# The second attention's pipeline in another order: projections, transposes and masks regrouped

**Profiler page.** How to read it: one execution, slowest core, us unless ns; L and a number is a source line. 1 busy time by engine, 2 the same in 40 slices (tenths; PEclk the granted TensorE clock), 3 DMA queues, 4 the chain that set the end, 5 groups by cost and what they waited for, 6 DMA issues and landing times. The chain is left out here.

```text
span 1646.8 us, 32509 instructions
## 1 busy us (share of the span) xinstructions
PE 1327.1 (81%) x11238; PEld 1090.1 (66%) x11238; DVE 1130.1 (69%) x2479; ACT 714.1 (43%) x1339; POOL 609.0 (37%) x383
## 2 busy tenths in 40 slices
PE   2998998957776887762688888888887899899986
PEld 2887777846665554432266666666676888888886
DVE  7999993656665359891678787877764645555556
ACT  3656665623332236552344444444434333343432
POOL 0000000243331039991576767676742441111110
PEclk9999999979997798986799999999996999999999
DMA  5243240000000212338113131313111338999985
GB/s 207 103 154 146 109 166 0 1 0 2 0 0 19 88 44 87 129 115 178 67 66 123 62 122 61 122 61 122 65 59 55 152 135 312 355 391 398 399 317 164
DMA packets 62612, 212.18 MB, mean 129 GB/s; under 512 B 13072, under 2 KB 40560, under 8 KB 47184
## 3 DMA queue, kind: packets, MB, share of 16 engines
q1 hardware_dynamic: 59136, 201.92, 33.6%
q0 software_dynamic: 3408, 9.38, 1.5%
HBM read 174.49 MB, written 36.78 MB: 128 GB/s over the span
## 5 line engine op out<-in xcount | busy, mean ns | idle before, releaser
L1779 PE MATMUL b_ps_f<-wb,b_xb 128*128 128x512 bf16 x576 | 140.2, 391 | 40.0 <-POOL b_xb L1658 37.7
L450 PE MATMUL ps_mean<-x,diag 128*128 128x256 f32 x512 | 118.1, 390 | 46.3 <-ACT diag L409 46.3
L2169 PE MATMUL g_u<-g_xg,w_b 128*128 128x128 bf16 x2574 | 151.4, 220 | 0.8 <-issue 0.8
L2169 PEld LDWEIGHTS g_u<-g_xg,w_b 128*128 128x128 bf16 x2574 | 148.3, 98 | 2.0 <-issue 0.9
L450 PEld LDWEIGHTS ps_mean<-x,diag 128*128 128x128 f32 x512 | 98.7, 195 | 65.0 <-ACT diag L409 46.0
L2272 ACT ACTIVATE g_silu<-g_u 128x256 f32<-128x256 f32 x165 | 62.8, 384 | 171.8 <-PE g_u L2169 169.9
L1377 POOL TENSOR_TENSOR h<-h,e_rnd 128x512 f32<-128x512 f32 x64 | 132.4, 2105 | 9.5 <-ACT e_rnd L1433 9.5
L1652 POOL TENSOR_TENSOR b_feat<-b_feat,b_frec 128x2048 f32<-128x2048 f32 x32 | 130.6, 4084 | 0.0
L2124 POOL DMA_INDIRECT expert_outputs<-g_y,g_dest x39 | 37.3, 956 | 242.3 <-DVE g_dest L2352 232.6
L1779 PEld LDWEIGHTS b_ps_f<-wb,b_xb 128*128 128x128 bf16 x576 | 57.4, 100 | 99.1 <-POOL b_xb L1658 38.5
L2180 PE MATMUL g_d<-w_b,g_hb 128*128 128x256 bf16 x935 | 114.8, 278 | 9.6 <-DVE h L2368 8.1
(11 more groups left out here) (265 smaller groups left out, 3121.3 us busy)
## 6 DMA issues: line engine op xcount, KB each, us to landing
w_b<-expert_words SPq DMA_DIRECT2D x40, 2176.0 KB, 7.6
x<-in_x SPq DMA_DIRECT2D x16, 2048.0 KB
b_whole<-in_f_words SPq DMA_DIRECT2D x16, 1224.0 KB, 7.6
expert_words<-b_halves SPq DMA_DIRECT2D x32, 612.0 KB, 4.0
e_grow<-gates SPq DMA_DIRECT2D x8, 1024.0 KB, 4.8
g_xr<-slots SPq DMA_DIRECT2D x39, 130.0 KB
slots<-zero SPq DMA_DIRECT2D x1, 4992.0 KB, 18.6
w_b<-expert_outputs SPq DMA_DIRECT2D x8, 512.0 KB, 7.2
```

Of the source, the lines that this page charges most:

```text
L450: last = pe.matmul(ps_mean[a.b][:, 0:D], diag[:, a.k, k * P:(k + 1) * P], x[:, a.k, k * D:(k + 1) * D], start=(k == 0), stop=(k == BLK - 1))
L1779: last = pe.matmul(out[:, cols], xb[:, a.b, xh, c * P:(c + 1) * P], wb[:, wh, j, c, cols], start=(i == 0), stop=(i == len(parts) - 1))
L2169: last = pe.matmul(ps_u[n.b][i][:, j * SB:(j + 1) * SB], w(c0, P), x(xh, kc), start=(m == 0), stop=(m == len(parts) - 1))
```

**Starting point.**

| what | value |
|---|---|
| median of 3 runs | 1645.36 us (1644.24 to 1653.23) |
| profiled execution's own time | 1648.6 us |
| its span | 1646.8 us |
| granted TensorE clock, mean over the span | 0.929 |
| PE / DVE / ACT / POOL busy over the span | 81% / 69% / 43% / 37% |
| second attention, 785 to 1236 us: PE / DVE / ACT / POOL busy | 383.37 / 342.40 / 200.70 / 295.16 us |

**Reference program.**

```python
def _feature_map(t, K):
    f = jnp.einsum('hdf,bhld->bhlf', K, t)
    feats = jnp.concatenate([softmax(f, axis=-1), softmax(-f, axis=-1)], axis=-1)
    return jnp.maximum(feats, EPS)
q, k, v = _heads(x @ Wq), _heads(x @ Wk), _heads(x @ Wv)
qf, kf = _feature_map(q, Kq), _feature_map(k, Kk)
kv = jnp.cumsum(kf[:, :, :, None, :] * v[..., None], axis=2)
o = jnp.einsum('bhlf,bhldf->bhld', qf, kv)
z = jnp.einsum('bhlf,bhlf->bhl', qf, jnp.cumsum(kf, axis=2)) + EPS
y = (o / z[..., None]).transpose(0, 2, 1, 3).reshape(x.shape[0], x.shape[1], H * HD)
return y @ Wo
```

**Modification.** Three engines get another order within a pass; no operation is added or dropped. On TensorE the second projection and `values(.., 3)` come ahead of the wait for the features and of `features(p, 0)`; the first half of the value projection comes between `features(p, 0)` and `scores(p, 0)`, its second half between `features(p, 1)` and `scores(p, 1)`. On ScalarE the second exponential comes ahead of the copies of the outputs. On VectorE `extremes(p, 1)` comes ahead of `normed(.., 3)`, `shifted(p, 1)` ahead of `masked(a, 0)`, and `summed(p, 0)` ahead of `masked(a, 1)`.

```diff
--- before.py
+++ after.py
@@ -1726,10 +1726,11 @@
                     exponential(p, 0)
                 if before:
                     features(p, 1)
+                if now:
+                    exponential(p, 1)
                 if done:
                     outputs(p)
                 if now:
-                    exponential(p, 1)
                     values(p)
                 if before:
                     features(p, 2)
@@ -1834,24 +1835,24 @@
                     project(p, 0)
                 if done:
                     values(p.at(-2), 2)
-                if before:
-                    pe.wait_ge(S["feat_ready"], a.t * 2 + 2)
-                    features(p, 0)
                 if now:
                     project(p, 1)
                 if done:
                     values(p.at(-2), 3)
                 if before:
+                    pe.wait_ge(S["feat_ready"], a.t * 2 + 2)
+                    features(p, 0)
+                if now:
+                    project(p, 2, (0,))
+                if before:
                     scores(p, 0)
                     features(p, 1)
                 if now:
-                    project(p, 2, (0,))
+                    project(p, 2, (1,))
                 if before:
                     scores(p, 1)
                 if done:
                     outputs(p)
-                if now:
-                    project(p, 2, (1,))
                 if before:
                     features(p, 2)
                 if done:
@@ -1951,17 +1952,18 @@
                     normed(p.at(-2), 2)
                 if now:
                     shifted(p, 0)
+                if now:
+                    extremes(p, 1)
                 if done:
                     normed(p.at(-2), 3)
+                if now:
+                    shifted(p, 1)
                 if before:
                     masked(a, 0)
                 if now:
-                    extremes(p, 1)
-                    shifted(p, 1)
+                    summed(p, 0)
                 if before:
                     masked(a, 1)
-                if now:
-                    summed(p, 0)
                 if done:
                     combined(p.at(-2))
                 if now:
```

**Forecast.** The prediction took a ring of VectorE, ScalarE and GpSimd to bound the second attention, with TensorE's delayed product now holding back the second scaling: 14 passes x 1.75 us = about 25 us on 1645.4, so 1670 us, range 1654 to 1683.

**Effect.** Run time went up by 3.2%.

| | before | after |
|---|---|---|
| median | 1645.96 us (4 runs, 1644.24 to 1653.23) | 1699.2 us (4 runs, 1696.59 to 1702.97) |
| ratio after to before, 95% interval | | 1.0317 (1.0279 to 1.0354) |
| span of the profiled execution | 1646.8 us | 1701.2 us |
| granted TensorE clock, span | 0.929 | 0.918 |
| from the first to the last bounding of the second half (15 passes) | 812.50 to 1216.44: 403.9 us | 811.86 to 1267.19: 455.3 us |

The kernel is 3.2% slower, twice the forecast loss. The 15 passes of the second attention hold 51.4 of the 54.4 us between the two spans. In the middle of the stage a pass took 27.0 to 27.2 us and now takes 30.3 to 30.5 us; in 6 of the 15 passes it takes 30.9 to 31.9 us. Only the first pass did not grow (24.9 before, 24.3 after).

A forecast was written before the change was run, and what follows sets the result against it.

The forecast's parts named there:

- the forecast loss: Whole kernel: about 25 us on 1645.4 us, from 14 passes at 1.75 us each.
- the ring of engines: Second attention: bounding, extremes, shifts, second exponential, fold, both scalings, bounding again; one turn takes 27.18 us.
- GpSimd's last scaling: Second attention: claimed as the only thing VectorE waits for in its cycle of engines, 1.77 us.
- the second exponential starts about 0.7 us earlier: ScalarE, second attention: the first mask now follows both shifts, so the exponential can start about 0.7 us sooner.
- the second scores wait for the mask: TensorE, second attention: with a single score buffer, the second scores start at about 959.7, 4.1 us later than before.
- the product starts some 3.3 us late: TensorE, second attention: output product at about 962.9, as half a value projection, about 0.9 us, left the stretch before it.
- 1.8 us of the delay is absorbed: Before the second scaling: reciprocal ended at 965.94, scaling began at 967.77, so that slack takes up 1.8 us.
- this remainder: Second scaling: 1.5 to 1.9 us of delay left in each turn after the slack.
- the whole loss of a turn: Second attention: 1.5 to 1.9 us a turn, counted as 1.75 us over some 14 passes, about 25 us.
- the forecast term: Second attention: delay left at the second scaling, 14 x 1.75 = about 25 us.
- The strongest way to the other side: TensorE's tail has more slack, so each of 14 passes is 0.7 us shorter: about 1636 us; chance of over 0.5% faster 0.07.
- the failed step: Second attention: taking the delay left at the second scaling as the full loss, 14 x 1.75 = about 25 us.

**Why the prediction was wrong.**

The measured cause: the change sets two delays in series on the ring of engines that paces the second attention. First, GpSimd's scaling of the features' second half (the second scaling) starts 1.5 us later in the pass. Second, VectorE's bounding of the first half, which used to begin just ahead of that scaling, now begins inside it and is held until its end, and the second half's bounding, which opens the next pass, comes 1.7 us later still. With the order of mask, exponential and output copies put back and the first bounding issued ahead of the scaling, a pass fell from 30.4 to 27.4 us (27.1 before), and the kernel from 1.0317 to 1.0088 times the kernel before.

- **That a ring of VectorE, ScalarE and GpSimd paces the stage, and not one engine.** Right: the second half's bounding opens every pass, and the delays along this ring add up to the longer pass. The prediction also said that VectorE waits in it only for GpSimd's last scaling (1.77 us). That is not so: in the same pass of before VectorE waited 1.61 us for the output product, and this wait grew to 5.04 us.
- **That the second exponential starts about 0.7 us earlier.** Right: 13.21 instead of 14.02 us into the pass.
- **That the second scores wait for the mask, since the score buffer is single, and the product starts some 3.3 us late.** Right in size, 3.16 us. It names the mask as the main cause, though, and the output copies, which now stand behind ScalarE's exponential, as an addition. Either of the two blocks: with the mask alone put back the kernel took 1699.28 us, as much as the changed kernel's 1699.2; with the copies alone put back it took 1720.33 us; with both it took 1681.41 us.
- **That 1.8 us of the delay is absorbed and 1.5 to 1.9 us remain for the scaling.** Right: the scaling starts 1.44 us later in the pass shown, and 1.5 to 1.6 us on average in the others at the full clock.
- **That this remainder is the whole loss of a turn, 14 x 1.75 = 25 us.** This step failed. It took the distance from the second scaling's start to the second half's bounding, 4.65 us, as fixed. The rows of before, in which the first half's bounding comes first:

```profile
...
963.34 0.42 DVE L1940 TENSOR_TENSOR h<-b_ps_o,h 128x256 f32 x1 [1.61 <-PE b_ps_o L1826]
...
967.54 1.36 DVE L1913 TENSOR_SCALAR b_feat<-b_feat 128x2048 f32<-128x2048 f32 x1
...
967.77 4.62 POOL L1652 TENSOR_TENSOR b_feat<-b_feat,b_frec 128x2048 f32<-128x2048 f32 x1
...
```

  The bounding went first by 0.23 us, took 1.36 us, and the scaling took 4.62 us. In the changed kernel the first half's scaling was done long before, but VectorE waited for the output product, so its bounding came 1.53 us behind the start of the second half's scaling (1016.25 and 1014.72), lasted 3.17 us, to just behind the scaling's end, and a normalisation, a mask and the second bounding queued behind it: 6.35 us. That is 1.7 us a pass and 22 us in sum, nearly as large as the whole loss that was forecast. Moving that bounding alone behind the last mask took 1.55 us off a pass at the full clock, and over 14 passes the distances fell by 21.6 us (1689.35 us for the kernel). Putting such a collision into the kernel before cost 0.6 us a pass (ratio 1.0041). The trace of before held one such collision: in its last pass the bounding began 0.24 us behind the scaling, took 4.46 us, and the distance was 6.26 us.

```profile
...
1210.42 4.46 DVE L1913 TENSOR_SCALAR b_feat<-b_feat 128x2048 f32<-128x2048 f32 x1
...
```

- **The clock was not in the sum.** Three passes of the changed kernel, and two stretches of 4 us inside the first two:

```profile
core 0: us, PE busy (x) PEld busy (x) DVE busy (x) ACT busy (x) POOL busy (x), PEclk, DMA share, GB/s
928.40:960.32 31.92, 26.08 (x161) 19.82 (x161) 23.07 (x34) 12.84 (x16) 17.65 (x7) 0.95 0.22 80
990.75:1021.07 30.32, 25.65 (x161) 18.64 (x161) 22.92 (x34) 12.73 (x16) 17.66 (x7) 0.94 0.22 83
1021.07:1051.50 30.43, 24.16 (x160) 18.09 (x159) 22.93 (x34) 12.73 (x16) 17.67 (x7) 1.00 0.22 82
...
997.00:1001.00 4.00, 3.45 (x15) 1.68 (x13) 3.71 (x6) 2.88 (x3) 0.83 (x1) 0.57 1.03 362
942.00:946.00 4.00, 3.35 (x15) 3.35 (x16) 2.77 (x4) 1.92 (x2) 3.03 (x3) 0.58 0.00 0
```

  The clock fell to the lower of its two levels, 1.2 GHz instead of 2.4, for most of either stretch. At 997 us, 6 us into its pass, this cost nothing: the pass took 30.32 us. At 942 us, 14 us into its pass, the second scores took 2.07 us instead of 1.16, behind a wait of 2.39 us of TensorE for the mask, and the pass took 31.92 us:

```profile
...
942.65 2.07 PE L1800 MATMUL b_ps_s<-b_fT 128*128 128x128 f32 x8 [2.39 <-DVE b_sc L1920]
...
```

  Six of the 15 passes have their slow stretch in such a place, on the second scores or just behind them, and start the second scaling 1.2 to 1.6 us later than comparable passes at the full clock, some 8 us together. With the order put back and the bounding ahead of the scaling, the clock was 1.00 from 860 to 1200 us. That TensorE's waits made the clock fall is only argued, from the two going together; no run separates them.

The parts add up. Over the 14 passes behind the first, the starts of the second scaling moved by 29.9 us in sum: 14 x 1.55 = 22 us for the delay that the prediction had, and some 8 us for the clock. The distances from this start to the second bounding grew by 22.1 us, the collision; it is 1.7 us in each of 13 passes, since the last one collided before as well. That is 52.0 us, and the first pass became 0.6 us shorter: 51.4 us, as measured. So the forecast term itself was about right (22 us measured, 25 forecast), and what was missing is the collision and the clock. The strongest way to the other side, that TensorE's tail has slack enough, came to nothing.

The Trainium skill's page "SBUF — State Buffer", section "Who interferes with whom", has a rule that bears on the failed step: a `tensor_scalar` of VectorE in a mode that uses two ports and any instruction of GpSimd take turns on one shared pair of ports, and "Issue order, not op shape, decides who blocks." The traces agree: 0.23 us ahead of the scaling, in the kernel before, the bounding took 1.36 us and the scaling 4.62; 0.14 us behind it, in the kernel with the mask and the copies put back, the bounding took 4.57 us and the scaling 3.62.

**What to carry to other kernels.**

When two instructions of different engines hold each other up, a forecast has to follow not only how much later one becomes ready, but which of the two then begins first. Here, with the bounding 0.23 us ahead of the scaling, the next bounding began 4.65 us behind the scaling's start; with the bounding 0.14 us behind it, 6.36 us. A shift of less than 0.4 us turned the order and cost 1.7 us in each pass. A duration that is longer than the same instruction's elsewhere (3.17 beside 1.22 us) can be a wait that no column of idle time shows; the longest of a group, beside its usual one, is worth a look (4.46 beside 1.23 us in the kernel before). Where a stage is a ring, count every place in microseconds from one fixed event of the pass, before and after; the step where the difference grows is the cause, and an order is undone as a whole, since one of two blocking moves put back alone gave nothing (the mask, 1699.28 us) or was worse (the copies, 1720.33 us).

**What the runs showed of the hardware.**

- The cost of this collision is not symmetric. If the bounding goes first, the scaling takes 4.6 instead of 3.6 us, 1.0 us more; if the scaling goes first, the bounding takes 3.2 to 4.6 instead of 1.2 us, and ends right behind it (1014.72 + 3.62 = 1018.34, and 1016.25 + 3.17 = 1019.42, the latter about a bounding's own 1.2 us behind the scaling's end).
- Ahead of the scaling, too, the bounding can be held. GpSimd has a short subtraction of 0.68 us in front of the scaling; a bounding that began 0.09 us behind this subtraction's start and 0.55 us ahead of the scaling (1029.52, in the kernel with the bounding put ahead) took 1.68 us instead of 1.22, and the scaling still waited for it.
- A lower granted clock cost time in the changed kernel only where TensorE was on the ring. The pass from 990.75 to 1021.07 us had a mean clock of 0.94 and took 30.3 us, as one with a clock of 1.00 did; one with a mean clock of 0.95, where the slow stretch fell on the second scores, took 31.9 us.
